# A longer lag of the values behind the scores, and earlier loads of half of W_o, in a transformer layer on eight cores

### What does this kernel compute?

```python
# per sequence: x is 2048 x 2048, 16 heads of 128
c_kv = x @ W_dkv;  x_dq = x @ W_dq
k_rope = rope(x @ W_kr);  q_rope = rope(x_dq @ W_qr[h])
q_nope = x_dq @ W_qc[h];  k_nope = c_kv @ W_uk[h];  v = c_kv @ W_uv[h]
score = q_nope @ k_nope.T + q_rope @ k_rope.T        # causal
attn = softmax(score / sqrt(128))
out = concat_over_heads(attn @ v) @ W_o
x = layernorm(x + out)
x = layernorm(x + ffn(x))    # gate, up, down: quantised weights
```

### What does the change do?

Three things are changed. `LAG0`, the number of score steps between the last score of a group and its first value product, goes from 12 to 16, which is two heads. The loads of the W_o row blocks 4 to 11 go to the projections of the second and third block of tokens, four in each, behind GpSimd's additions for the keys; there they go into the memory of `xT` blocks that have been used up, and signal on semaphores of the earlier loads. The other eight stay in the attention, one every fourth group. The output projection takes the early blocks first.

```diff
-LAG0, LAG1 = 12, 13
+LAG0, LAG1 = 16, 13
...
+EARLY_WO = (4, 5, 6, 7, 8, 9, 10, 11)
+LATE_WO = (0, 1, 2, 3, 12, 13, 14, 15)
...
+        def wo_landed(k):
+            if k in LATE_WO:
+                n = LATE_WO.index(k)
+                return dWo[n % 2], 16 * (n // 2 + 1)
+            if k < 8:
+                return dX0[k - 4], 32
+            return (dX[0], dX[1], dWa, dTb)[k - 8], 48
...
+            def wo_load(k):
+                s, landed = wo_landed(k)
+                if landed > 16 and k in LATE_WO:
+                    g.wait_ge(s, landed - 16)
+                g.dma_start(wob[k][:, :], wo_in[k, :, :]).then_inc(s, 16)
...
                     x_part(3, 8, 8, dX[2])
+                elif t < 3:
+                    g.wait_ge(pP, fill_no(t, "kb", 0))
+                    for k in range(4 * t, 4 * t + 4):
+                        wo_load(k)
...
-            wo_load(0)
+            wo_load(LATE_WO[0])
             for gi in range(NG0):
-                if gi >= 2 and gi % 2 == 0:
-                    wo_load(gi // 2)
+                if gi % 4 == 2 and gi < 30:
+                    wo_load(LATE_WO[gi // 4 + 1])
                 divide(gi)
...
-                for k in range(16):
+                for k in EARLY_WO + LATE_WO:
                     if ti == 0:
-                        t.wait_ge(dWo[k % 2], 16 * (k // 2 + 1))
+                        t.wait_ge(*wo_landed(k))
```

More of the change, by code:

```diff
@@ L779, in pool_program @@
                                     r2[s][:, :], ALU.add).then_inc(gA, 1)
[L781 to L784, removed]
             def divide(gi):
@@ L1045, in out_projection @@
                                      wob[k][:, e * 512:(e + 1) * 512],
-                                     start=k == 0, stop=k == 15)
-                        if k == 15:
+                                     start=k == EARLY_WO[0], stop=k == LATE_WO[-1])
+                        if k == LATE_WO[-1]:
                             m.then_inc(pW, 1)
```

### Where does the old version spend its time?

One profiled execution on the slowest core, in us unless ns is written; L12 is line 12 of the kernel. 1 busy time (PEld: TensorE's weight loads), 2 busy tenths in 40 slices (PEclk: granted clock), 3 DMA queues, 4 the chain that ended last, 5 costly groups with the idle time before them and its releaser, 6 DMA issues.

```text
span 2624.9 us, 35868 instructions; the slowest of 8 cores (2576.0 to 2624.9 us)
## 1 busy us (share of the span) xinstructions
PE 2372.9 (90%) x11072; PEld 1077.2 (41%) x11072; DVE 1526.0 (58%) x2638; ACT 748.4 (29%) x1449; POOL 412.7 (16%) x635
## 2 busy tenths in 40 slices
PE   4956689798999999799998999989999999999998
PEld 1323344243444444344443444434444444444443
DVE  2466635787778884547774223348877777613344
ACT  3456611565556663003442000002212212200000
POOL 5655500000000001101111100001111111110000
PEclk9977799799999999999999999999999999999999
DMA  9778885699999999967999477668897666577667
GB/s 155 135 141 150 145 215 159 116 169 143 148 148 164 163 147 156 182 162 131 173 185 193 90 150 155 124 65 133 156 172 106 86 88 87 86 150 164 138 149 196
DMA packets 464938, 378.92 MB, mean 144 GB/s; under 512 B 334064, under 2 KB 362736, under 8 KB 462448
## 3 DMA queue, kind: packets, MB, share of 16 engines
q0 software_dynamic: 77424, 168.39, 43.7%
q1 hardware_dynamic: 387328, 208.24, 35.8%
HBM read 399.68 MB, written 65.01 MB: 177 GB/s over the span
## 4 chain that ended last, share of the span: by engine, by line
PE 68%; DMA 14%; DVE 5%; issue 5%; SPq 3%; ACT 2%; POOL 2%; DVEq 0%; ACTq 0%; POOLq 0%
PE SC L1140 8%; PE SA L1140 7%; PE SB L1140 6%; PE SD L1140 5%; PE SD L1079 5%; PE SD L1195 5%; PE SC L1195 5%; PE SA L1195 5%; PE SB L1195 5%; DMA PTo<-PGo 3%; DMA PTo<-P 3%; PE SC L1079 3%; PE SC L1005 2%; SPq L572 2%; PE SA L977 2%
## 5 line engine op out<-in xcount | busy, mean ns | idle before, releaser
L1519 DVE TENSOR_REDUCE nmx<-SA 128x1 f32<-128x1024 f32 (+7 forms) x171 | 188.6, 1103 | 58.0 <-PE SA L977 34.5
L1313 ACT ACTIVATE P<-SA,nmx 128x1024 bf16<-128x1024 f32 x128 | 142.9, 1116 | 164.3 <-DVE nmx L1519 162.0
L1519 DVE TENSOR_REDUCE nmx<-SB 128x1 f32<-128x384 f32 (+7 forms) x171 | 129.1, 755 | 63.5 <-PE SB L983 62.9
L1588 DVE TENSOR_SCALAR dw<-dw 128x2048 bf16<-128x2048 bf16 x40 | 27.3, 690 | 212.5 <-DMA dw<-wd 212.5
L1477 ACT COPY zt<-SA 128x512 f32<-128x512 f32 x8 | 4.7, 587 | 505.4 <-PE SA L1195 499.5
L1079 PE MATMUL SD<-yT,gw 128*128 128x512 f16 x512 | 130.4, 381 | 0.0
L1588 DVE TENSOR_SCALAR dwf<-dwf 128x2048 bf16<-128x2048 bf16 x43 | 29.5, 689 | 172.3 <-DMA dwf<-wd 149.9
L1140 PE MATMUL SA<-ys_m,a_0a 128*128 128x512 f16 x512 | 122.6, 383 | 7.7 <-DVE ys_m L1642 7.7
L1079 PE MATMUL SD<-yT,uw 128*128 128x512 f16 x512 | 128.6, 379 | 0.0
L884 POOL DMA_DIRECT2D a_0a<-wg x128 | 68.2, 534 | 379.1 <-PE SA L1140 168.0
L1140 PE MATMUL SA<-yT,a_0a 128*128 128x512 f16 x512 | 121.5, 380 | 0.6 <-DVE zt L1648 0.6
(11 more groups left out here) (283 smaller groups left out, 4730.4 us busy)
## 6 DMA issues: line engine op xcount, KB each, us to landing
a_0a<-wg POOLq DMA_DIRECT2D x128, 256.0 KB, 5.8
a_1a<-wu POOLq DMA_DIRECT2D x128, 256.0 KB, 5.9
dwf<-wd POOLq DMA_DIRECT2D x43, 512.0 KB, 7.2
dw<-wd POOLq DMA_DIRECT2D x40, 512.0 KB, 8.8
z_d<-zy SPq DMA_DIRECT2D x72, 256.0 KB, 4.3
rl<-z_d SPq DMA_DIRECT2D x72, 256.0 KB, 7.1
zy<-y_d SPq DMA_DIRECT2D x64, 256.0 KB, 10.9
gw<-wg POOLq DMA_DIRECT2D x24, 512.0 KB, 7.2
```

The source lines that it names most:

```text
L1313: s.activation(probs(h, i)[:, k0:k1], score_bank(st)[:, 0:k1 - k0], AF.Exp, bias=nmx[:, g % 4, c, i % 4:i % 4 + 1], accum_out=lsum[:, g % ...
L1519: v.tensor_reduce(nmx[:, g % 4, c, i % 4:i % 4 + 1], score_bank(st)[:, 0:k1 - k0], AX.X, ALU.max, negate=True).then_inc(vM, 1)
L1588: v.tensor_scalar(buf[:, :], buf[:, :], -128.0, None, ALU.add).then_inc(vWd, 1)
```

### How long did it take before?

| What | us |
|---|---|
| time, median of 3 runs (lowest, highest) | 2650.54 (2633.06, 2890.52) |
| the profiled execution's own time | 2626.42 |
| its span on the slowest core, the one shown | 2624.9 |
| TensorE busy in the whole span | 2372.9 |
| VectorE busy | 1526.0 |
| ScalarE busy | 748.4 |
| GpSimd busy | 412.7 |
| first score after the projections, about | 149 |
| last value product before the output projection, about | 338 |
| one GpSimd issue of a W_o load (line 784), median | 0.577 |
| from that issue to landing, median | 6.4 |

### What happened to the run time?

The kernel now needs 0.6% less time.

The kernel takes 2632.75 us after the change (median of 21 runs; 2648.44 us before, also 21). The ratio leaves out the slow runs (seven of the 21 after, most of them with a lower clock on one die; the other fourteen have a median of 2625.27 us): it is 0.994, with a 95% interval of 0.9913 to 0.9967, so faster by about 16 us (8.7 to 23.0 us).

A forecast was written before the change was run, and what follows sets the result against it. No engine was full; in-order TensorE waited 31.3 us for transposes, with DMA, at 0.87, the tightest resource. 24 - 2 - 5 gave 17 us, from about 2635 to 2618 us, range 2592 to 2644 us.

The forecast's parts named there:

- The sum: First-query attention and projections: 24 us of transpose waits saved, less 2 us of late values and 5 us of issues: 17 us.
- The 2 us at the end: End of the first 1024 queries' attention: four more steps of values after the last score cost about 2 us.
- TensorE carries the gain to the end: After the stage the order of work is unchanged, so TensorE keeps the 17 us gain to the kernel's end.
- The level: Whole kernel: from a fast level of about 2635 us, between profiled execution and median, to 2618 us.
- Two causes side by side: First-query attention: longer lag gives transposes a third more score steps; moving eight loads frees about 29 us of DMA time.
- 27.2 us of copy waits stay: First-query attention: head products' waits for ScalarE's copy, 27.2 us, were to remain after the change.
- the strongest rival: Early loads delay projections 10 us or more, two-head buffers return the wait on ScalarE; near 2650 us, no separate chance.
- The cost in the projections: Projections: eight GpSimd issues of 0.58 us for the early loads cost some 5 us.

### Why the prediction held, and which of its steps did not

The main cause of the measured gain is the longer lag: with it alone the kernel took 0.9942 of the time before (interval 0.9906 to 0.9979), with the earlier loads alone 0.9983 (0.9951 to 1.0015), and with both 0.994 (0.9913 to 0.9967). TensorE works through scores and value products in order, so that a value product that has to wait for its transposed probabilities stops the next scores too. Those waits were 31.3 us in the kernel before; with the lag alone one piece of 4.0 us is left on the slowest core, with the loads alone 26.0 us. "Stage" here is the attention of the first 1024 queries, from its first score to the first product of the output projection; stages are given as means of the eight cores.

- **The sum: right in its total, and partly by luck.** Forecast were 24 us saved of TensorE's waits for the transposes, less 2 us for four more steps of values at the end, so 22 us off the stage, and 5 us lost in the projections: 17 us. The stage lost 25.1 us (189.6 to 164.5) and the projections took 4.1 us more. That makes 21.0 us at the start of the output projection, 18.0 us at the last score of the second half of the queries, and about 16 us by the ratio of the whole kernel, whose interval is 8.7 to 23.0 us. But the 22 us were met by other terms. The waits for the transposes fell by more than 24 us, from 32.0 to 0.3 us in the mean of the eight cores, while those for ScalarE's copy rose from 26.3 to 40.0 us: about 18 us net. Some 8 us came from a term that the sum put at nothing: TensorE took 105.2 us instead of 113.2 for the same products of the stage, at a granted clock of 0.84 of 2.4 GHz instead of 0.77. The 2 us at the end showed with the lag alone (14.4 us instead of 12.9 from the last score to the output projection), and not with both changes (10.9 us).
- **TensorE carries the gain to the end: it fits.** With the lag alone the output projection starts 14.5 us earlier and the cores end 17.5 us earlier (mean spans of the runs that the ratio is taken from); with a third probability buffer on top of both changes it is 39.6 and 42.5 us. Whether the change itself loses some 5 us on the way (21.0 to about 16) is within the interval and stays open.
- **The level: 6 us too low.** The forecast time was 2618 us, from a start of 2635 us that lay between the profiled execution of 2626.42 us and the median of three runs. The runs from which the ratio is taken have a median of 2625.3 us after the change, and over 0.994 that puts the start at about 2641 us. (The median of all 21 runs, 2632.75 us, lies higher still.)
- **Two causes side by side: wrong.** The prediction put the longer slack and the 29 us of DMA time that leave the stretch side by side, and took DMA, at 0.87, for the tightest resource. With the loads alone the DMA share fell to 0.74 and the transposes landed in 7.3 us instead of 9.4, but the stage took 185.8 us instead of 189.6. It was bound by the latency from a group's last score to its transposes, set against the 12 steps, and not by the DMA engines' throughput: with a third probability buffer the same stage runs in 145.5 us at a DMA share of 0.95.
- **Together they are worth more than apart.** The stage lost 15.0 us by the lag, 3.8 us by the loads, and 25.1 us by both. With the lag in place the loads shorten the stage from 174.6 us to 164.5 us (from 171.4 us, if a core with an outlying stage is left out). The traces show a way. A transposition of a head's second group takes 6.9 us on SyncE's queue with a W_o load beside it and 4.1 us without one, and after the change ScalarE waits only for those with a load; there are 56 of them on the eight cores where there were 120 before. How much of the 10 us comes this way was not measured by itself. For the whole kernel the loads added nothing to the lag that can be measured (0.994 against 0.9942).
- **"27.2 us of copy waits stay": wrong.** TensorE's waits for ScalarE's copy of the value sums grew to 42.8 us on the slowest core. The prediction named the way, as a part of the strongest rival: the probabilities stay two heads deep, so ScalarE waits for the transposes where TensorE did. It does so for 20.5 us, and since its copies stand behind its exponentials, the wait comes back to TensorE as a wait for the copy. With a third buffer for the second group of each head the wait of ScalarE is gone, the copy waits are 20.6 us, and the kernel takes 0.9856 of the time before (0.9807 to 0.9904). So the new bound of the stage was the depth of the buffers, set against transpositions that a load beside them made longer; the change took 25.1 us off the stage where the change and a third buffer together take 44.1 us (189.6 to 145.5).
- **The cost in the projections: right, and for the reason given.** The eight issues stand in two groups of 2.21 and 2.17 us between GpSimd's additions, and the first score comes 4.1 us later (4.8 us with the loads alone). GpSimd waits for VectorE once behind each group, 5 and 11 us, and that idle time did not take the issues up: its first addition for the keys of the third block follows that of the second by 32.7 us instead of 30.6, and that of the fourth follows that of the third by 25.6 us instead of 23.2 (means of eight cores; 30.8 and 23.2 us with the lag alone). The loads also made the spills slower on core 3 (`k_d` from `ks` landed in 9.3 us instead of 4.3), with no wait of TensorE's for them on that core. The Trainium skill, "DMA: Bandwidth & Descriptors", section "SWDGE vs HWDGE vs iDMA", says that DMAs which change the type are issued by GpSimd, in whose case software writes the descriptors. These loads turn float32 into bfloat16, and the trace agrees that each costs GpSimd time, 0.55 us.

### What carries over to other kernels?

Where an engine that works in order waits for a DMA, compare the latency of the whole chain with the number of steps given to it before relieving the DMA engines: here 4 more steps took 15.0 us off the stage, and a DMA share lowered from 0.87 to 0.74 took off 3.8 us. Once the first wait is gone the engines run ahead to the next limit, so count the depth of every buffer in the chain. A growing wait for an engine's copy can be that engine's own wait for a buffer, one step removed. The Trainium skill, "Trainium Kernel Development and Optimization", section "Best Practices", advises to double-buffer for performance. Here two buffers were in place and a third took another 19.0 us off the stage. When a forecast comes out right, add up its terms by the trace as well: here a net of 18 us of waits and 8 us of faster products stood in for the forecast 22 us. And pay attention to what a load costs the engine that issues it: eight issues in a chain of additions were 4.1 us.

### What did the runs show of the hardware?

Granted clock and waits moved together. In the stage, on the slowest core each time, the mean granted clock of TensorE, as a share of 2.4 GHz with 1.2 GHz as its lower level, was 0.76 before (149 to 338 us), 0.79 with the loads alone (149 to 334 us), 0.85 after the change (149.1 to 314.5 us) and 0.91 with the third buffer (149 to 294 us); TensorE was busy 60%, 61%, 63% and 67% of those stretches (113.08 of 189, 113.40 of 185, 104.23 of 165.4, 96.66 of 145 us). The products were faster where the clock was higher: with the third buffer 654 products took 96.66 us, 148 ns each, after the change 657 took 104.23 us, 159 ns each, and with the loads alone 667 took 113.40 us, 170 ns each. So part of the gain of a removed wait was faster products. That the removed waits raised the clock is not shown by itself, as no run changed one without the other.

A transposition of 128 x 3328 bfloat16, issued by SyncE, took longer when GpSimd had just issued a W_o load of 512 KB. In the five kernels, the 408 with a load issued at most 5 us before them took 5.7 to 13.5 us on SyncE's queue (medians of the kernels 6.9 to 7.3), and the 232 others 3.8 to 5.4 us (medians 4.0 to 4.1).
